# Cross-attention in a decoder layer: the products with values moved to the steps with a turn

**Profile.** How to read it: one execution, slowest core, us unless ns; L and a number is a source line. 1 busy time by engine, 2 the same in 40 slices (tenths; PEclk the granted TensorE clock), 3 DMA queues, 4 the chain that set the end, 5 groups by cost and what they waited for, 6 DMA issues and landing times.

```text
span 1881.5 us, 28821 instructions
## 1 busy us (share of the span) xinstructions
PE 1808.7 (96%) x9769; PEld 1290.4 (69%) x9769; DVE 1060.9 (56%) x2125; ACT 980.8 (52%) x2045; POOL 290.6 (15%) x831
## 2 busy tenths in 40 slices
PE   6999999999999999998899998999999999999998
PEld 4677777776777777765544443444389999999997
DVE  7433434343433434355587887878654337677666
ACT  3533444343443434433488887888742136666651
POOL 1000000000000000014145453443111500000015
PEclk9999999999999999999999999999989999999999
DMA  3100000000100000000000006000010448888756
GB/s 145 34 1 1 23 1 34 1 1 25 34 1 1 23 1 1 1 6 6 1 1 7 2 23 249 0 1 1 1 49 23 168 134 294 274 273 305 262 166 224
DMA packets 73387, 131.58 MB, mean 70 GB/s; under 512 B 4512, under 2 KB 35232, under 8 KB 73248
## 3 DMA queue, kind: packets, MB, share of 16 engines
q1 hardware_dynamic: 68128, 113.01, 17.3%
q0 software_dynamic: 5120, 16.78, 2.6%
HBM read 96.75 MB, written 33.03 MB: 69 GB/s over the span
## 4 chain that ended last, share of the span: by engine, by line
PE 83%; DVE 7%; issue 4%; ACT 4%; POOL 2%; DMA 0%; POOLq 0%; DVEq 0%; ACTq 0%
PE ps L152 37%; PE ps L158 10%; PE ps L1055 8%; PE ps L1273 8%; PE ps L977 7%; PE ps L1156 5%; PE ps L1136 3%; DVE xmax L1573 2%; PE ps L1146 2%; ACT xp L1400 1%; POOL xq L788 1%; PE ps L1209 1%; DVE stats L169 1%; PE ps L976 1%; DVE al L1602 1%
## 5 line engine op out<-in xcount | busy, mean ns | idle before, releaser
L1573 DVE TENSOR_REDUCE xmax<-ps 128x1 f32<-128x512 f32 x512 | 324.7, 684 | 80.8 <-PE ps L1136 72.0
L1400 ACT ACTIVATE xp<-ps 128x512 f32<-128x512 f32 x512 | 281.2, 613 | 58.4 <-PE ps L1146 58.3
L1332 ACT ACTIVATE probs<-ps,nmax 128x128 f32<-128x128 f32 (+3 forms) x256 | 135.3, 528 | 295.1 <-DVE nmax L1546 294.1
L1546 DVE TENSOR_REDUCE nmax<-ps 128x1 f32<-128x128 f32 (+3 forms) x256 | 125.7, 491 | 236.1 <-PE ps L977 234.9
L1136 PE MATMUL ps<-k,q 64*128 64x512 f32 x496 | 192.3, 455 | 7.6 <-DVE xmax L1573 7.5
L977 PE MATMUL ps<-k_t,q_t 128*128 128x128 f32 (+3 forms) x512 | 195.2, 463 | 0.0
L1146 PE MATMUL ps<-q3m,k 64*128 64x512 f32 x512 | 192.0, 453 | 2.1 <-ACT xp L1400 2.1
L1136 PEld LDWEIGHTS ps<-k,q 64*128 64x128 f32 x496 | 79.3, 185 | 136.5 <-DVE xmax L1573 78.5
L1055 PE MATMUL ps<-pt,v_s 128*128 128x128 f32 (+3 forms) x512 | 156.7, 450 | 2.3 <-ACT pt L1370 1.9
L158 PE MATMUL ps<-ident,probs 128*128 128x128 f32 x704 | 124.1, 280 | 25.3 <-DVE probs L1511 14.5
L158 PEld LDWEIGHTS ps<-ident,probs 128*128 128x128 f32 x704 | 88.7, 143 | 76.6 <-issue 45.1
(11 more groups left out here) (179 smaller groups left out, 3357.4 us busy)
## 6 DMA issues: line engine op xcount, KB each, us to landing
w_raw<-in_w_t SPq DMA_DIRECT2D x56, 704.0 KB, 6.0
w_raw<-in_w_t SPq DMA_DIRECT2D x28, 768.0 KB, 5.8
rows_x<-w_raw SPq DMA_DIRECT2D x1, 9984.0 KB, 29.9
mixed<-rows_x SPq DMA_DIRECT2D x39, 256.0 KB, 4.4
rows_y<-y_s SPq DMA_DIRECT2D x39, 256.0 KB, 5.4
w_raw<-in_w_qkv_t SPq DMA_DIRECT2D x4, 1536.0 KB, 6.5
res<-in_x SPq DMA_DIRECT2D x4, 1024.0 KB, 12.3
w_raw<-in_w_proj_t SPq DMA_DIRECT2D x4, 1024.0 KB, 5.6
```

The lines of the kernel that those rows point to most:

```text
L1332: act.activation(probs[:, u % 4, 0:w], ps[:, S_BANK + u % 2, 0:w], ACT.Exp, bias=nmax[:, u % 4:u % 4 + 1], accum_out=rsum[:, u % 4:u % 4 + ...
L1400: act.activation(xp[:, kv % 2, h, t, :], ps[:, XST + BANKS[n], :], ACT.Exp, scale=X_SCALE).then_inc(s_xe, 1)
L1546: dve.tensor_reduce(nmax[:, u % 4:u % 4 + 1], ps[:, S_BANK + u % 2, 0:w], AX_X, ALU.max, negate=True).then_inc(s_max, 1)
L1573: dve.tensor_reduce(xmax[:, slot, i, h:h + 1], ps[:, bank, :], AX_X, ALU.max, negate=True).then_inc(s_xmax, 1)
```

**Old kernel.**

| | before |
|---|---|
| median of three runs | 1888.1 us |
| the profiled execution: its own time | 1883.22 us |
| its span in the profile | 1881.5 us |
| TensorE busy, share of the span | 96% |
| VectorE, ScalarE, GpSimd busy | 56%, 52%, 15% |
| mean granted TensorE clock | 0.987 of full speed |
| TensorE, VectorE, ScalarE busy in 1030 to 1140 us (cross-attention) | 105.8, 87.6, 90.3 us of 110 |

**Task.**

```python
def _L0_xattn_ref(q, k, v):          # q: (4, 512, 512), k = v = ctx: (4, 512, 128)
    ...                              # 32 query heads of 16, 8 key/value heads, 4 query heads for each
    scores = jnp.einsum('bkgsd,bktd->bkgst', qh, kh) / scale
    weights = jax.nn.softmax(scores, axis=-1)
    out = jnp.einsum('bkgst,bktd->bkgsd', weights, vh)
```

**Patch.** The list of steps is built by `cross_steps`, for all three engines at once. The products with values (numbered 0 to 3) stood in the steps with odd numbers: 1, 3, 5 and 7. They now stand in the steps 1, 4, 6 and 7, still behind the turn of their step. The turns keep their steps: 0, 1, 2, 4, 6 and 7.

```diff
+WITH_VALUES = (1, 4, 6, 7)
+
+
 def cross_steps(kv, m_left):
...
         if k in turns and (m_left >= turns[k][2] if turns[k][0] != "o" else kv >= 2):
             ops.append(("t",) + turns[k])
-        if kv >= 1 and m_left >= -1 and k % 2:
-            ops.append(("pv", k // 2))
+        if kv >= 1 and m_left >= -1 and k in WITH_VALUES:
+            ops.append(("pv", WITH_VALUES.index(k)))
         ops.append(("end", k))
```

**After the run.** Change in run time: +0.51%.

| | before | after |
|---|---|---|
| median of ten runs, us | 1887.76 (1879.15 to 1889.91) | 1896.39 (1893.75 to 1899.66) |
| ratio, 95% interval | 1 | 1.0051 (1.0038 to 1.0063) |
| the profiled execution, its span, us | 1883.22, 1881.5 | 1899.55, 1897.8 |
| mean granted clock | 0.987 | 0.984 |

A forecast was written before the change was run, and what follows sets the result against it. The prediction took TensorE, paced by the ScalarE exponentials that free its three score banks, to bound cross-attention. Waits of +0.5 +0.65 -0.45 = +0.7 us an item over 32 items added 22 us to 1888.1: 1910 us, range 1893 to 1922.

The forecast's parts named there:

- TensorE's work stays as it is: Cross-attention: scores, turns and products with values are 12.7 us an item of pure TensorE work, which the change leaves alone.
- The eighth step's wait of 0.45 us: Eighth step of an item: its wait for an exponential of the seventh goes, saving about 0.45 us.
- The seventh step waits some 0.5 us: Seventh step, behind the bare sixth of 0.65 us: a bank takes 1.2 us to come free, adding some 0.5 us.
- The fifth step waits 0.6 to 0.7 us: Fifth step, behind the bare fourth: ScalarE takes the third step's turn before the exponentials, adding 0.6 to 0.7 us.
- The sum: Whole cross-attention: +0.5 +0.65 -0.45 = +0.7 us an item, over 32 items +22 us.
- The way to the other side: TensorE's later work absorbs both new waits, only the removed 0.45 us counts: 1874 us; chance of faster 0.08.

**Why the prediction was right in direction and wrong in size.**

The main cause of the 8.6 us: the change leaves the fourth and the sixth step with nothing but their four score matmuls, 0.65 us, while the bank of a transposed score comes free only when ScalarE has exponentiated it, 1.21 us after the start of its step, and later where ScalarE has a turn to copy first. TensorE then waits 0.64 us in the fifth and 0.41 us in the seventh step of an ordinary item (one in which VectorE has no work for a later stage), and saves only 0.49 us in the eighth. With exponentials and row maxima that read 64 of the 512 columns the two placements differ by 1.0 us over 30 of the 31 measured distances between items instead of 10.0; with the maxima alone made short the ordinary items of the new placement's middle batches keep their 14.23 us, so it is ScalarE's exponentials that the new waits end with.

- **TensorE's work stays as it is, 12.7 us an item; only its waits move.** Right: a product with values is 1.00 us, a turn 0.58 to 0.59 us and the scores 0.65 us before and after.
- **The eighth step's wait of 0.45 us, for an exponential of the seventh, goes.** Right in size, and only in part in cause. The step's scores took 1.16 us for 0.65 us of work before and take 0.67 us after, so 0.49 us came back. But in the kernel before with short maxima and whole exponentials the same stretch takes 0.96 us: the exponential accounts for 0.31 us of the old wait, and the last 0.20 us were VectorE's, whose row maximum frees the bank of the step's last score. That the sum of both came near 0.45 us is luck. The step waits for so late an exponential because 16 tiles don't go evenly round three banks: by the list `BANKS`, whose last two places are 2 and 1, the eighth step's second transposed score takes the bank of the seventh's second one, and that one's exponential ends at 1107.29, 1.65 us after the seventh step began at 1105.64.
- **The seventh step waits some 0.5 us, as a bank takes 1.2 us and the sixth step lasts 0.65 us.** Right in mechanism: the bank takes 1.21 us and the wait is 0.41 us. The waiting tile is the second of its step, so less than 1.21 - 0.65 = 0.56 us is lost.
- **The fifth step waits 0.6 to 0.7 us, as ScalarE copies the third step's turn first.** Right: 0.64 us. What the forecast didn't say is that this copy also holds the fifth step's first transposed score, which multiplies by what is copied; the exponential behind it still ends last. With exponentials and maxima of 64 columns 0.18 us of this wait stay, with the copy as long as before.
- **The sum, +0.7 us an item over 32 items, 22 us.** This step failed. It has two faults. The size: 0.64 + 0.41 - 0.49 = 0.56 us by the steps, 0.53 us by the items of the middle batches, and only 0.42 us in the first and last. The count: of the 31 distances between items, 21 grew, by 9.8 us together. Nine others changed by 0.08 us at most, and the long one with the low clock shrank by 0.5 us. Eight of the nine are "heavy" items, in which VectorE also makes statistics or normalized rows; they took 14.09 to 14.52 us before, and take 14.07 to 14.52 us now, since the new waits lie in time that TensorE spent waiting for VectorE anyway. Of the terms, the seventh step's 0.5 us was the most mis-sized: it measured 0.41 us. The runs show that VectorE has a part in both faults, and all of the second: with maxima of 64 columns the heavy items fall to the time of the ordinary ones in both placements, and the difference of the placements grows from 10.0 us to some 19 us over the same 30 distances (16.8 us between the medians). Of these 9 us more, about 5 come from the eight heavy items, which now pay like the others, and about 4 from the ordinary ones, whose difference grows from 0.53 to 0.72 us in the middle batches, as the old wait no longer has VectorE's part. The forecast priced one item that happened to be ordinary and multiplied it by all.
- **The way to the other side, that later work takes up the new waits and only the saving counts.** In the ordinary items it didn't happen: behind the new waits TensorE does the same work in the same time. In the heavy ones the new waits were absorbed, by the wait for VectorE that had been there before.

The parts of the change can't be priced alone and added. With only the second product moved (to the fifth step) 30 items take 413.2 us, with only the third moved (to the seventh) 411.3 us, with both 412.8 us, against 402.8 us before. The third's move alone makes another wait, of 0.98 us in the sixth and seventh step together: the division of the results then falls directly ahead of the maxima that the seventh step's scores need, and in that kernel VectorE ends the wait. With the second product in the fifth step VectorE has the time for it, and the wait is 0.41 us. Why the ordinary items of the first and last batch are 0.1 us less affected than those of the middle batches was not tried.

The Trainium skill, "Perfetto Trace Analysis", section Identifying Performance Opportunities, says that the same gap repeating on the engine that should be saturated can mean that there isn't enough SBUF or PSUM for the next tile. The trace agrees: the waits recur in every ordinary item, TensorE is recorded as 96% busy, and they end when one of three PSUM banks comes free, with the matmuls' recorded durations hiding them.

**What to carry to other kernels.**

In a ring of buffers that is asked for again in the next step (here two tiles a step, three banks), compare the time until a buffer comes free, from the start of the step that fills it (here 1.21 us), with the shortest step of the writer (here 0.65 us). The difference (0.56 us) is somewhat more than the wait where the reader does nothing else (0.41 us), and the wait is longer where the reader has other work first (0.64 us, behind the copy of a turn). Look also at where the ring closes, as a buffer may come round sooner there. Work without a ring, such as a product that accumulates, is what fills a step up to that time, so spread it over the steps that have nothing else, not over those that already have a turn. And before a cost per iteration is multiplied, list the times of all iterations: those that another engine already paces won't pay it, and here nine of 31 didn't. A wait that is to go may have two readers behind it: the kernel with one of them made short says how much belongs to each.

**What the runs showed of the hardware.**

Four score matmuls of 512 columns take 0.65 us of the chain where one recorded duration alone is 0.39 to 0.50 us: each multiplies over 64 of the 128 rows. In the sixth step a score and a transposed score of the other half of the rows both start at 1112.73. The Trainium skill, "TensorE: Matmul & The Clock Gate", section Part 3: Packing small matmuls — row/col tiling, says that matmuls with fewer than 128 rows placed in different row groups run at the same time. The trace agrees: the two that start at 1112.73 are recorded with 0.49 us each, and the four of the step take 0.65 us of the chain.

In every kernel one item near the middle of the stage takes 20 to 24 us. A stretch of 10 us of it, before the change and then after (us, then busy us and instructions of TensorE, its weight loads, VectorE, ScalarE and GpSimd, granted clock, share of the DMA engines, GB/s):

```profile
1140.00:1150.00 10.00, 6.93 (x29) 2.99 (x33) 4.21 (x7) 2.88 (x6) 0.70 (x3) 0.66 1.04 386
```

```profile
1150.00:1160.00 10.00, 7.35 (x31) 3.29 (x32) 5.29 (x9) 3.44 (x7) 0.94 (x4) 0.66 1.03 383
```

TensorE was 6.9 and 7.4 us busy of 10, at a mean granted clock of 0.66 of 2.4 GHz, while the DMA engines ran full. Two shorter stretches of the kernel before show what came first:

```profile
1139.00:1142.00 3.00, 0.01 (x1) 0.00 (x0) 0.00 (x0) 1.21 (x3) 1.62 (x7) 1.00 1.04 391
1143.00:1149.00 6.00, 5.93 (x23) 2.52 (x23) 3.09 (x6) 1.67 (x3) 0.00 (x0) 0.50 1.03 383
```

TensorE and VectorE stand still while the clock is still at 2.4 GHz, and then TensorE works at 1.2 GHz. So the low clock comes behind the idle time and doesn't cause it. All eight kernels have such a gap ahead of it, of 3.9 to 7.2 us on TensorE. What holds VectorE, for which TensorE waits in this kernel, is not shown: the profile names nothing that it waited for, and that the DMA engines run full at the time doesn't prove them the cause. The item's length differs between kernels by up to 4 us (20.1 to 24.1 us), which is as much as some of the differences looked for here; so it is left out of the sums above.
